# A four-layer graph network: the third propagation fused with layer 3's projections, and layer 3 on tiles of 128 edges

**Profiler page.** One profiled execution on the slowest core, in us unless ns is written; L12 is line 12 of the kernel. 1 busy time (PEld: TensorE's weight loads), 2 busy tenths in 40 slices (PEclk: granted clock), 3 DMA queues, 4 the chain that ended last, 5 costly groups with the idle time before them and its releaser, 6 DMA issues.

```text
span 14210.1 us, 349666 instructions
## 1 busy us (share of the span) xinstructions
PE 10696.0 (75%) x110544; PEld 9484.2 (67%) x110545; DVE 8449.5 (59%) x17797; ACT 5033.3 (35%) x16099; POOL 8334.9 (59%) x7913
## 2 busy tenths in 40 slices
PE   5277767799899986998576777866777777777775
PEld 5255555677777766887455555655777777777775
DVE  9777777899999998999211111023444444444443
ACT  0155555688888876998000000001101110111111
POOL 0144444567677675888655553005777777777774
PEclk8699999999999998999899999985555555555555
DMA  9711111244444441111999999972222222222225
GB/s 361 106 34 34 34 34 34 77 153 156 148 158 153 155 146 45 33 32 38 336 388 374 386 387 379 405 284 77 76 76 76 75 76 76 76 75 76 76 76 52
DMA packets 2067669, 2073.05 MB, mean 146 GB/s; under 512 B 1358023, under 2 KB 1599305, under 8 KB 2057164
## 3 DMA queue, kind: packets, MB, share of 16 engines
q1 hardware_dynamic: 1494492, 759.83, 19.7%
q10 hardware_dynamic: 359536, 973.13, 17.8%
q0 software_dynamic: 212992, 332.69, 8.9%
HBM read 1453.81 MB, written 610.89 MB: 145 GB/s over the span
## 4 chain that ended last, share of the span: by engine, by line
PE 23%; DMA 22%; DVE 17%; issue 14%; POOL 13%; DVEq 5%; SPq 5%; ACT 1%; ACTq 1%; POOLq 0%
DMA area<-countfile 16%; POOL area L909 13%; PE bank L1039 5%; PE bank L1023 3%; DVE area L1955 3%; DVEq L1681 3%; PE bank L1041 3%; PE bank L1175 2%; DMA area<-fileA 2%; DVE area L1688 2%; PE bank L1120 2%; DMA area<-table,area 2%; PE bank L1077 2%; PE bank L1158 2%; SPq L608 2%
## 5 line engine op out<-in xcount | busy, mean ns | idle before, releaser
L790 POOL DMA_INDIRECT fileA<-area,posS x3328 | 4354.6, 1308 | 1274.6 <-issue 928.0
L909 POOL DMA_INDIRECT area<-table,area x3328 | 3364.9, 1011 | 1974.1 <-DMA area<-fileA 1009.5
L1120 PE MATMUL bank<-area 128*128 128x128 f16 x28812 | 1968.7, 220 | 776.9 <-DMA area<-countfile 684.3
L1120 PEld LDWEIGHTS bank<-area 128*128 128x128 f16 x28812 | 1623.7, 98 | 1121.9 <-DMA area<-countfile 1053.7
L1175 PE MATMUL bank<-area 128*128 x6656 | 1526.2, 424 | 1094.3 <-DVE area L2112 1093.0
L1175 PEld LDWEIGHTS bank<-area 128*128 128x128 f32 x6656 | 1450.1, 330 | 1158.9 <-issue 1158.9
L1039 PE MATMUL bank<-area 128*128 128x261 f16 x9604 | 1931.6, 279 | 19.6 <-DVE area L1764 10.3
L1329 ACT COPY area<-bank 128x512 f32<-128x512 f32 x832 | 447.1, 589 | 4005.8 <-PE bank L1165 4005.8
L1041 PE MATMUL bank<-area 128*128 128x131 f16 x9604 | 1791.3, 223 | 0.0
L784 POOL COPY posS<-area 128x8 int32 x416 | 188.5, 453 | 2509.2 <-DMA area<-fileB 2508.9
L2101 DVE TENSOR_TENSOR area<-area 128x512 f32<-128x512 f32 x416 | 292.8, 704 | 2106.9 <-DMA area<-table,area 2106.9
(11 more groups left out here) (289 smaller groups left out, 19086.2 us busy)
## 6 DMA issues: line engine op xcount, KB each, us to landing
area<-countfile ACTq DMA_DIRECT2D x2058, 448.0 KB
countfile<-area SPq DMA_DIRECT2D x686, 448.0 KB
fileA<-area SPq DMA_DIRECT2D x64, 1742.0 KB, 40.9
area<-fileA SPq DMA_DIRECT2D x416, 268.0 KB
area<-in_edge_attr SPq DMA_DIRECT2D x1664, 64.0 KB
fileA<-area,posS POOLq DMA_INDIRECT x3328
area<-table,area POOLq DMA_INDIRECT x3328
recB<-fileB SPq DMA_DIRECT2D x1664, 7.0 KB
```

The lines of the kernel that those rows point to most:

```text
L790: pool.indirect_dma_start(fileA, bass.IndirectOffsetOnAxis(ap=posS[:, r, t:t + 1], axis=0), rowA[:, r, t, :], None).then_inc(s_scA[r], 16)
L909: pool.indirect_dma_start(gat[:, q, t, :], None, table[LAST], bass.IndirectOffsetOnAxis(ap=rec[:, q, t, A_IDX:A_IDX + 1].bitcast(I32), axi ...
L1120: mm = nc.tensor.matmul(bank[2 * par + h][:, 0:XW], cring[:, k % RINGC, j, h * P:h * P + P], X2[p % 2][:, a, :, :].rearrange("p k f -> p ( ...
```

**Starting point.**

| what | value |
|---|---|
| time, median of 3 runs | 14278.38 us (14267.38 to 14279.55) |
| profiled execution, its own time / span | 14211.62 us / 14210.1 us |
| TensorE matmuls busy | 10696.0 us (75%) |
| VectorE busy | 8449.5 us (59%) |
| GpSimd busy | 8334.9 us (59%) |
| ScalarE busy | 5033.3 us (35%) |
| granted TensorE clock, mean | 0.825 |

**Task.**

```
# layer 2: three propagations, their mean
norm = deg_inv_sqrt[row] * deg_inv_sqrt[col]
for _ in range(3):
    x = segment_sum(norm[:, None] * x[row], col)
    acc = acc + x
x = x_in + acc / 4
# layer 3, 4 heads of 16
h = maximum(layernorm(x), 0)
q_i = einsum('nhd,hde->nhe', h, Wq)[idx_i]          # idx_i = src
k_j = einsum('nhd,hde->nhe', h, Wk)[idx_j]          # idx_j = dst
v_j = einsum('nhd,hde->nhe', h, Wv)[idx_j]
alpha = (q_i * w_ij * k_j).sum(-1) / 4 * (pair_mask * phi)[:, None]
out = x + segment_sum(alpha[..., None] * v_j, idx_i)
```

**Modification.** The third propagation gets a loop of its own. As soon as a window of two blocks is summed, VectorE updates and normalises it, TensorE turns and projects it to queries, keys and values together, one or two windows later, and ScalarE copies those out. Its count matrices are loaded by SyncE rather than by ScalarE. The table of layer 3 holds keys and values, so that the messages are weighted values and no projection of `acc` follows. Layer 3 takes the records in tiles of 128 edges of one source block: the block's edges are padded to 128 rather than 256, there are 101 iterations (3,223 tiles at most, 32 in an iteration), each tile has a sum of its own, which VectorE adds to `acc`, and the records are loaded in pieces of one row (268 bytes) rather than of two. At the end the two halves of the nodes are added and stored one after the other. In the placement, `into_slots` runs in two halves, after the third and the fourth group of the ranking.

```diff
+    TILES = E // P + NBLK
+    IT3 = -(-TILES // (NPART * PT))
+    assert IT3 * NPART * PT <= NG * JT
     SLOTS = NG * GROUP
...
+        def load_counts(eng, p, w, first, last):
...
+                part = k * CA // HALFB
+                a0 = k * CA - part * HALFB
+                eng.dma_start(cring[:, k % RINGC, :, :],
+                              countfile[part][bass.ds(w, 1), :, a0:a0 + CA, :].rearrange("o s a d -> (o s) a d")
+                              ).then_inc(s_c[k % RINGC], 16)
...
-            for k in range(4):
+            sp.dma_start(tilefile.rearrange("o (p j) -> (o p) j", p=P), tile_i[:, :, :].rearrange("p g j -> p (g j)")).then_inc(s_blk, 16)
+            for k in range(1, 4):
...
-            sp.wait_ge(s_y, LAST + 1)
+            load_counts(sp, 2, 0, 0, ACH)
+            sp.wait_ge(s_tab, 5 * 32)
+            sp.wait_ge(s_x1, 16)
+            sp.dma_start(tmp, node_rows(xfile)).then_inc(s_xr, 16)
+            with sp.Fori(1, NW) as w:
+                load_counts(sp, 2, w, 0, ACH)
+            sp.wait_ge(s_prc, NW)
             tv = node_rows(table[LAST])
             sp.dma_start(tv[:, :, 0:F], tmp).then_inc(s_tab, 16)
             sp.dma_start(tv[:, :, F:2 * F], h_sb).then_inc(s_tab, 16)
+            sp.wait_ge(s_y, LAST + 1)
             sp.wait_ge(s_tab, 32 * (LAST + 1))
-            sp.dma_start(blkA, blkfile[0:1, :]).then_inc(s_blk, 16)
+            sp.dma_start(blkA, tilefile).then_inc(s_blk, 16)
             for r in range(SR):
...
                     if not isfirst(i):
                         sp.wait_ge(s_agg, i * NPART + (q + 1 - NPART))
-                    g = i * (NPART * PG) + q * PG
-                    sp.dma_start(rec[:, q, :, :].rearrange("p (g j) c -> p g (j c)", j=JT),
-                                 fileA_v[:, bass.ds(g, PG), :, :].rearrange("p g j c -> p g (j c)")).then_inc(s_rec[q], 16)
-            turns(sp, ITERS, load_parts)
+                    sp.dma_start(rec[:, q, :, :], fileA_v[:, bass.ds(i * (NPART * PT) + q * PT, PT), :]).then_inc(s_rec[q], 16)
+            turns(sp, IT3, load_parts)
             sp.wait_ge(s_y, LAST + 2)
-            sp.dma_start(node_rows(out[0:(NBLK - 1) * P, :]), x_sb[:, 0:NBLK - 1, :]).then_inc(s_out, 16)
+            sp.dma_start(node_rows(out[0:half * P, :]), x_sb[:, 0:half, :]).then_inc(s_out, 16)
+            sp.wait_ge(s_y, LAST + 3)
+            sp.dma_start(node_rows(out[half * P:(NBLK - 1) * P, :]), x_sb[:, half:NBLK - 1, :]).then_inc(s_out, 16)
             sp.dma_start(out[(NBLK - 1) * P:N, :], x_sb[0:REST, NBLK - 1, :]).then_inc(s_out, 16)
-            sp.wait_ge(s_out, 32)
+            sp.wait_ge(s_out, 48)
...
-            def into_slots(i, q):
+            def into_slots(i, q, groups):
                 n = i * NPART + q
-                pe.wait_ge(s_slot, n + 1)
-                if not (isfirst(i) and q < 2):
...
-                for t in range(PT):
+                if groups[0] == 0:
...
+                for t in range(groups[0] * JT, groups[-1] * JT + JT):
...
-                mm.then_inc(s_placed, 1)
+                if groups[-1] == PG - 1:
+                    mm.then_inc(s_placed, 1)
...
-                    if part_before(i, q, 1):
-                        into_slots(*part_before(i, q, 1))
+                        if k >= PG // 2 and part_before(i, q, 1):
+                            into_slots(*part_before(i, q, 1), range(2 * k - PG, 2 * k - PG + 2))
...
+            def turn(w, par):
+                pe.wait_ge(s_hn, w + 1)
+                if not isfirst(w):
+                    pe.wait_ge(s_trc, w)
+                nc.tensor.transpose(bank[4][:, 0:P], turned_in[:, par, :], ident[:, :]).then_inc(s_tr, 1)
+            def project(w):
+                pe.wait_ge(s_trc, w + 1)
+                if not isfirst(w):
+                    pe.wait_ge(s_prc, w)
+                nc.tensor.matmul(bank[5][:, 0:6 * F], hT[:, :], Wqkv[:, :, :, :].rearrange("p b k f -> p (b k f)"),
+                                 start=True, stop=True).then_inc(s_pr, 1)
+            def finish_window(w, par):
+                if not (isinstance(w, int) and w < 2):
+                    project(w - 2)
+                if not isfirst(w):
+                    turn(w - 1, 1 - par)
...
                         window(p, i * 2 + par, par)
+                        if p == 2:
+                            finish_window(i * 2 + par, par)
...
+            finish_window(NW, NW % 2)
+            project(NW - 1)
...
                 for t in range(PT):
-                    k = t // JT
-                    mm = nc.tensor.matmul(bank[4 + q % 2][:, k * F:k * F + F], left[:, t, :], right[:, t, :],
-                                          start=(t % JT == 0), stop=(t % JT == JT - 1))
+                    mm = nc.tensor.matmul(bank[4 + q % 2][:, t * F:t * F + F], left[:, t, :], right[:, t, :], start=True, stop=True)
...
-                pe.load(breg, blkA[0:1, bass.ds(i * (NPART * PG) + q * PG, PG)])
...
-                                          q_sb[:, bass.ds(blocks[t // JT], 1), :].rearrange("p b f -> p (b f)"),
+                                          q_sb[:, bass.ds(blocks[t], 1), :].rearrange("p b f -> p (b f)"),
                                           start=True, stop=True)
...
-            turns(pe, ITERS, pairs, first=1, last=1)
-            sums(ITERS - 1, NPART - 1, oh[:, NPART - 1, :, :], msg[:, (NPART - 1) % 2, :, :])
-            project(Wvb[:, :, :].rearrange("p b f -> p (b f)"), 2 * F, NBLK // 2)
+            turns(pe, IT3, pairs, first=1, last=1)
...
                 if p < 2:
-                    load_counts(p + 1, 0, 0, RINGC)
-            act.wait_ge(s_tab, 5 * 32)
-            act.dma_start(tmp, node_rows(xfile)).then_inc(s_xr, 16)
-            root(5, slice(1, 2))
-            act.wait_ge(s_m, 1)
-            project(h_sb, 0)
+                    load_counts(act, p, 0, RINGC, ACH)
...
+            def projected(w):
+                act.wait_ge(s_pr, w + 1)
+                both = bank[5][:, 0:6 * F].rearrange("p (b k f) -> p b k f", b=2, k=3)
+                blocks = bass.ds(w * 2, 2)
+                for k, into in enumerate((q_new, tmp, h_sb)):
+                    a = nc.scalar.copy(into[:, blocks, :], both[:, :, k, :])
+                a.then_inc(s_prc, 1)
+            def turned(w):
+                act.wait_ge(s_tr, w + 1)
+                nc.scalar.copy(hT[:, :], bank[4][:, 0:P]).then_inc(s_trc, 1)
+            def root_of(w):
+                act.wait_ge(s_v3, w + 1)
+                nc.scalar.activation(var2[:, :], var2[:, :], ACT.Sqrt).then_inc(s_r3, 1)
+            def finish_window(w):
+                root_of(w)
+                if not (isinstance(w, int) and w < 2):
+                    projected(w - 2)
+                if not isfirst(w):
+                    turned(w - 1)
...
+            projected(NW - 2)
+            turned(NW - 1)
+            projected(NW - 1)
...
-            turns(act, ITERS, ones_out)
-            act.wait_ge(s_accd, 1)
-            project(acc, NBLK // 2)
+            turns(act, IT3, ones_out)
...
+            for k, unit in enumerate((P, GROUP)):
+                nc.vector.tensor_scalar(cnti[:, k, :], cntf[:, k, :], float(unit - 1), None, ALU.add).then_inc(s_dve, 1)
+                v.wait_ge(s_dve, nth())
+                nc.vector.tensor_single_scalar(cnti[:, k, :], cnti[:, k, :], unit.bit_length() - 1,
...
+            for k, unit, of, into in [(0, 2, j, tile_i[:, :, j]) for j in range(JT)] + [(1, 1, 0, blk_i[:, 1, :])]:
                 cmp = loose[:, 0:GC * NBLK].rearrange("p (g b) -> p g b", b=NBLK)
+                nc.vector.tensor_scalar(row_l, gnum[:, :], float(unit), float(of), ALU.mult, ALU.add).then_inc(s_dve, 1)
...
+                nc.vector.tensor_scalar(into, trash[:, 0, 0:GC], -1.0, None, ALU.add).then_inc(s_dve, 1)
...
-            for p in range(3):
+            for p in range(2):
...
             v.wait_ge(s_xr, 16)
-            nc.vector.scalar_tensor_tensor(x_sb, h_sb, 0.25, tmp, ALU.mult, ALU.add).then_inc(s_dve, 1)
-            v.wait_ge(s_dve, nth())
-            layernorm()
+            FSTEPS = 10
+            def final_blocks(w, par):
+                at = w * FSTEPS
...
+                if not isfirst(w):
+                    v.wait_ge(s_hn, w)
+                v.wait_ge(s_cuse, w * ACH + (2 * NW + 1) * ACH)
+                for h in range(2):
+                    a = nc.vector.tensor_reduce(total[:, h, :], bank[2 * par + h][:, 0:XW].rearrange("p (k f) -> p f k", f=F),
+                                                AX.X, ALU.add)
+                a.then_inc(s_l2ev, 1)
+                v.wait_ge(s_l2ev, w + (2 * NW + 1))
+                nc.vector.tensor_tensor(total[:, :, :], total[:, :, :], x_sb[:, blocks, :], ALU.add).then_inc(s_fin, 1)
+                v.wait_ge(s_fin, at + 1)
+                for h in range(2):
+                    here = h_sb[:, one[h], :].rearrange(flat)
```

(133 more changed lines are left out.)

68 lines of the change are left out of this document (33 added, 35 removed).

**Predicted.** Four different things set the pace where the change acts, GpSimd's gathers in layer 3. Terms -135 - 152 - 72 + 45 + 5 = -309 us gave 13,968 us, 8 times in 10 between 13,910 and 14,050.

**Outcome.** Faster: a run takes 2.2% less time than it did.

| kernel | time, median | beside the kernel before | ratio, 95% interval |
|---|---|---|---|
| changed, 4 runs | 13970.67 us (13949.52 to 13973.98) | 14278.97 us | 0.9782, 0.9769 to 0.9796 |
| changed, once more with another set of runs, 5 runs | 13952.83 us (13938.90 to 13970.81) | 14272.62 us | 0.9773, 0.9759 to 0.9786 |

The change makes the kernel 308 us faster, and 320 us in the second set. The two profiled executions differ by less: 14210.1 us before and 13948.0 us after, 262.1 us. Each border is the first or last start of a line's instructions in the trace, rounded to 0.1 us.

The account below looks back on a forecast made before the run.

Parts of the forecast that it names:

- Fused normalisation and projection: Between propagation and layer 3: of 162.2 us, one window's normalisation and two projections, some 10 us, stay open; minus 152 us.
- The end: After the last addition: 92 us before; two additions over half the nodes and the store take 20; minus 72 us.
- Twelve parts fewer: Layer 3, GpSimd's gathers: 101 iterations instead of 104 save 127 us, some 6 parts of slow padding add about 8; -135.
- VectorE's four more additions: In layer 3: the added additions on VectorE fit into idle time, at no cost.
- Record loads in short pieces: Layer 3: expected to fit idle time; with longer PE and VectorE work, strongest slower case, 0.9 us a part, 14,330 us; slower 0.04.
- Count loads on SyncE: Third propagation: loads wait for SyncE, busy with the scatter's loads until 8726.78, where ScalarE resumed at 8681.88; plus 45 us.
- SyncE would get through with the scatter sooner: Third propagation: the scatter going faster offsets the about 8 us for seven chunks ScalarE had already loaded.
- Ranking and placing: Placement in halves changes only the order on TensorE while VectorE sets the pace of sorting; nothing.
- The setup: At the start of the kernel: tile numbers cost about 5 us.
- The sum: Whole kernel: terms sum to -309 us, giving 13,968 us; faster 0.94, the same 0.02, slower 0.04.

**Why the prediction came out right, and where it did not.**

**The main cause** is work that stood by itself on the critical path and does so no more. Before, after the third propagation, 163.3 us went by in which all nodes were normalised and 49 pairs of blocks projected one after the other. The changed kernel does this window by window during the propagation, while the counts are still coming in from memory, and leaves 9.0 us of it: minus 154.3 us. The second is the number of parts in layer 3, minus 127.4 us for twelve fewer. The third is the projection at the end with its store, 92.2 us before and 20.6 us after. Against them stand 47 us in the propagations and 22 us in ranking and placing.

**Fused normalisation and projection, forecast -152, measured -154.3 us.** The forecast was that one window's work would be left in the open and the rest would hide behind the count loads. The reason held: the third propagation is paced by its count matrices from memory. From 8,840 to 9,240 us the DMA engines moved 406 GB/s before and 404 GB/s after, and a window took 15.93 us instead of 15.86 us while VectorE's busy time in those 400 us rose from 35.3 to 94.6 us. With the values projected ahead as well but without the fusion, the stretch grew to 194.3 us, so the fusion made this gain, and the earlier projection of the values by itself lengthens the stretch.

**The end, forecast -72, measured -71.6 us.** Two additions over half the nodes and their stores take the place of the last projection. With values projected ahead and nothing fused, the end fell by 71.7 us and the kernel by 41 us only, as the longer chain of pairs took 31.0 us back.

**Twelve parts fewer, forecast -135, measured -127.4 us.** The mechanism held for the parts with edges: with one gather of eight left out, a part took 9.40 us instead of 10.67 us, so GpSimd's issue sets the pace, and VectorE's four more additions cost nothing. The size came out by errors that cancel. The forecast took the twelve at 10.61 us each, as about half of them padding, and added 8 us for that. With twelve parts put back as parts of padding, they cost 162.3 us, 13.5 us each. By the traces the change removed seven slow parts and five others: the kernel before ends with 15 intervals of 13.7 us on average, the changed one with 8, and the changed one with as many parts as before with 20, because finer tiles turn padding inside the groups into parts of padding. Seven at 13.7 us and five at 10.5 us are 149 us, of which some 8 us went again, as the slow parts that remain take 14.1 us and the others 0.01 us more. Against two kernels with the layer 3 loop of the kernel before, at 4449.8 and 4450.2 us, the changed kernel's 4310.8 us are 139 us less; the profiled kernel before took 4438.2 us, as its parts were 0.03 us shorter than theirs. In the parts of padding the issue is not the limit: a packet of the gathers took 1.48 us instead of 0.21 us, and the DMA engines were busy for 0.94 of the time.

**Record loads in short pieces.** The forecast named them, in 1024 pieces for a part, as the strongest way to a slower kernel. It did not come to that. From 11,000 to 11,500 us the same queue moved 13.18 MB in 25,344 packets before and 12.90 MB in 48,880 after, for 10.2% and 12.1% of the DMA engines' time; the parts kept their pace. The Trainium skill, page "DMA: Bandwidth & Descriptors", section "Specifications", says that transfers need at least 512 bytes for the full line rate. The traces agree in direction, 536-byte pieces against 268-byte ones: per byte the time rose by a fifth (12.1 / 12.90 against 10.2 / 13.18), and it was time that the DMA engines had to spare (busy share 0.31 from 11,000 to 12,000 us).

**Count loads on SyncE, forecast +45, measured +47.3 us: right in the sum, wrong in its make-up.** The forecast put all of it down to SyncE's being busy with its loads for the scatter. With that order alone moved, the propagations took 31.6 us more. The step that failed is that the load of the nodes from xfile was left out of the account: it had stood in the open ahead of the normalisation, where VectorE waited 11.1 us for it, and now goes in among the counts. The changed kernel's first window was summed on TensorE at 8789.78 us and reduced 14.5 us later, when the nodes had come, and TensorE stood idle for 15.7 us over it. That is the rest of the 47 us. With the count loads alone moved, ScalarE loaded the nodes while TensorE stood still between the propagations, and the wait of 11.1 us went away; that kernel lost 18 us (4 to 33) and not 32. That SyncE would get through with the scatter sooner, which the forecast set against 8 us for chunks no longer loaded ahead, the runs do not show: its last load for the scatter began 1932 us after the first matmul of the propagations before and 1929 us after, and 1921 to 1948 us in all profiled kernels. The 47 us are also one execution's: in the five profiled kernels with the change the propagations took 2730.2 to 2753.5 us, against 2688.4 us.

**Ranking and placing, forecast nothing, measured +22.2 us.** That the halves on TensorE change nothing was right: with placement in one go the kernel took 13951.02 us beside 13952.83 us. That the stage would not change was wrong. VectorE needs 0.2 us more in one part of each of 104 iterations, with the same instructions, at the same two places in every kernel with the change; that makes 21 us, and the cause is open.

**The setup, forecast +5, measured +18.3 us** between the two profiled executions. It is hardly told from spread: the first ranking matmul came at 612.9, 622.2 and 627.1 us in three kernels with the old setup and at 624.1 to 631.2 us in five with the new one.

**The sum.** 13,968 us was forecast and 13970.67 us measured, and that closeness is luck. The stages of the profiled executions add up to -262 us, 47 us short of the forecast's -309 us: 22 us in ranking and placing that the forecast put at nothing, 13 us in the setup, 8 us in the twelve parts, 3 us in layers 0 and 1, and small ones. The medians say -308 us and, once more, -320 us, because the profiled execution of the kernel before, from which the forecast was worked out, was 67 us shorter than its median, and that of the changed kernel only 21 us. Of those 67 us, 21 to 26 can be found: in two kernels that share those stages with it, the setup took 9 to 14 us more and layer 3's parts 12 us more. The rest was not found. So two errors of 46 and 47 us cancel.

**What to carry to other kernels.**

Look for stretches where engines wait for each other in a chain of small steps between two big stages; if the stage ahead is paced by memory, its idle engines can do that work window by window, almost for free (154 us gained, 0.07 us paid in each of 49 windows). Moving work ahead without hiding it gives back part of the gain (31 of 72 us). When loads change their queue, look at what that queue has still to issue and at every other load that goes with them: the hand-over cost 32 us, and the one load put among them about 15 us, although it fitted into the idle time just before when another engine issued it. Padding is not free either, and can be dearer than work: a part of nothing but padding took 13.5 us here, a part with edges 10.6 us.

**What the runs showed of the hardware that was not expected.**

A part of padding, whose gathers all read one row of the table, takes 13.5 us where one with spread rows takes 10.6 us, though GpSimd issues the same instructions. Its gather packets of 4,096 bytes took 1.48 us instead of 0.21 us, so that the DMA engines were busy for 0.94 of the time while they moved 57 GB/s, against 0.27 and 77 GB/s. The loop of ranking took 0.2 us more in each iteration on VectorE in every kernel with the changed program, with the same instructions in it, in two steps of 0.11 and 0.09 us at the same two places. And three sets of runs of the kernel before had medians of 14243, 14273 and 14279 us, more apart than the runs of one set, so that effects of 20 us are only to be seen in the stages of the trace or beside each other.
